# A perceiver layer on one core: the main loop over halves of key blocks written out in full

**Trace summary.** One profiled execution on the slowest core, in us unless ns is written; L12 is line 12 of the kernel. 1 busy time (PEld: TensorE's weight loads), 2 busy tenths in 40 slices (PEclk: granted clock), 3 DMA queues, 4 the chain that ended last, 5 costly groups with the idle time before them and its releaser, 6 DMA issues.

```text
span 2621.6 us, 56193 instructions
## 1 busy us (share of the span) xinstructions
PE 2496.9 (95%) x16506; PEld 1838.8 (70%) x16506; DVE 1839.3 (70%) x3827; ACT 2033.5 (78%) x4945; POOL 416.1 (16%) x402
## 2 busy tenths in 40 slices
PE   4999999999999999999999999999999999999797
PEld 3677777777777677777777777776777777777574
DVE  5777776677676677676676676676677677776355
ACT  1788888888888788788788788887788888888323
POOL 3111121121121121121121121121121111110000
PEclk8999999999999999999999999999999999999898
DMA  4444434434434434433433433443433443443600
GB/s 137 120 107 122 107 90 118 104 90 117 106 93 111 105 92 113 108 95 108 109 97 104 108 96 107 109 100 102 109 99 103 109 102 102 103 104 79 230 5 9
DMA packets 180732, 270.44 MB, mean 103 GB/s; under 512 B 61152, under 2 KB 94432, under 8 KB 173152
## 3 DMA queue, kind: packets, MB, share of 16 engines
q1 hardware_dynamic: 177408, 266.03, 38.4%
q10 hardware_dynamic: 3168, 2.88, 0.3%
HBM read 104.84 MB, written 9.06 MB: 43 GB/s over the span
## 4 chain that ended last, share of the span: by engine, by line
PE 78%; issue 12%; DVE 3%; ACT 3%; DMA 1%; POOL 1%; SPq 1%; ACTq 0%; DVEq 0%; POOLq 0%
PE ps_proj L1086 18%; PE ps_proj L1118 16%; PE ps_tile L1157 15%; PE ps_out L1204 13%; PE ps_unit L1172 12%; ACT ps_tile L620 2%; DVE block_neg_max L829 1%; POOL ctx_lo L551 1%; PE ps_proj L1255 1%; DVE v_sb L811 1%; ACT probs L611 1%; PE ps_out L1304 1%; PE ps_tile L1255 1%; DMA turned_stats<-stats_t 0%; SPq L463 0%
## 5 line engine op out<-in xcount | busy, mean ns | idle before, releaser
L829 DVE TENSOR_REDUCE block_neg_max<-ps_tile 128x1 f32<-128x512 f32 x1568 | 1080.4, 690 | 648.4 <-PE ps_tile L1157 609.0
L611 ACT ACTIVATE probs<-ps_unit 128x512 f32<-128x512 f32 x1568 | 935.9, 598 | 384.9 <-PE ps_unit L1172 270.5
L620 ACT ACTIVATE ps_tile<-ps_tile,block_neg_max 128x512 f32<-128x512 f32 x1568 | 1037.7, 662 | 72.4 <-DVE block_neg_max L829 64.3
L1157 PE MATMUL ps_tile<-k_stack,q_stack 96*128 96x512 f32 x1568 | 674.5, 430 | 65.2 <-ACT ps_tile L620 55.2
L1172 PEld LDWEIGHTS ps_unit<-q_stack,k_stack 98*128 98x128 f32 x3136 | 597.9, 192 | 125.4 <-ACT probs L611 6.6
L1172 PE MATMUL ps_unit<-q_stack,k_stack 98*128 98x256 f32 x3136 | 635.4, 285 | 2.2 <-ACT probs L611 2.2
L1157 PEld LDWEIGHTS ps_tile<-k_stack,q_stack 96*128 96x128 f32 x1568 | 296.2, 189 | 295.5 <-issue 164.8
L1204 PE MATMUL ps_out<-probs,v_sb 128*32 128x256 f32 x6272 | 428.8, 392 | 0.0
L575 POOL TENSOR_TENSOR o_acc<-o_acc,alpha_cols 128x256 f32<-128x256 f32 x196 | 145.6, 763 | 1572.4 <-DMA alpha_cols<-rows 1572.4
L1086 PE MATMUL ps_proj<-ctx_hi,wk_hi 128*128 128x512 f32 x784 | 311.6, 397 | 12.3 <-POOL ctx_lo L551 12.3
L551 POOL TENSOR_TENSOR ctx_lo<-ctx_raw,ctx_hi 128x512 fp32r<-128x512 f32 x196 | 252.7, 1290 | 437.7 <-DVE ctx_hi L693 427.5
(11 more groups left out here) (185 smaller groups left out, 1614.2 us busy)
## 6 DMA issues: line engine op xcount, KB each, us to landing
k_stack<-k_hi SPq DMA_DIRECT2D x784, 128.0 KB, 2.4
ctx_raw<-in_ctx SPq DMA_DIRECT2D x49, 1024.0 KB, 6.2
k_stack<-k_lo SPq DMA_DIRECT2D x392, 128.0 KB, 2.3
alpha_cols<-rows SPq DMA_DIRECT2D x196, 128.0 KB
weight_raw<-in_w_gate_up SPq DMA_DIRECT2D x22, 256.0 KB, 4.3
turned_stats<-stats_t SPq DMA_DIRECT2D x98, 48.0 KB, 1.5
q_stack<-turned_stats SPq DMA_DIRECT2D x196, 8.0 KB, 2.0
integer_weights<-weight_int ACTq DMA_DIRECT2D x22, 128.0 KB, 3.8
```

The costliest lines, as they stand in the source:

```text
L611: nc.scalar.activation(probs[:, (s // 2) % KT, s % 2, :], ps_unit[:, s % 2, :], ACT.Exp).then_inc(unit_exped, 1)
L620: nc.scalar.activation(ps_tile[:, s % 2, :], ps_tile[:, s % 2, :], ACT.Exp, bias=block_neg_max[:, eta, s:s + 1], accum_out=block_sum[:, et ...
L829: nc.vector.tensor_reduce(block_neg_max[:, (r - 1) % 2, s:s + 1], ps_tile[:, s % 2, :], AX.X, ALU.max, negate=True).then_inc(tile_maxed, 1)
L1157: nc.tensor.matmul(ps_tile[:, s % 2, :], q_stack[0:ROWS, head, P * (s % QT):P * (s % QT + 1)], k_stack[back // 2][0:ROWS, head, :], start= ...
```

**Timings so far.**

- median of 3 runs: 2624.09 us
- span of the profiled execution: 2621.6 us
- TensorE (PE) busy: 2496.9 us, 95%
- ScalarE (ACT) busy: 2033.5 us, 78%
- VectorE (DVE) busy: 1839.3 us, 70%
- GpSimd (POOL) busy: 416.1 us, 16%
- instructions with a record: 56193
- mean granted TensorE clock: 0.980
- mean DMA rate: 103 GB/s
- instruction queues q14 and q8: 126 packets, 1.03 MB and 30 packets, 0.49 MB
- chain that ended last: PE 78%, issue 12%, DVE 3%, ACT 3%

**Computes.**

```python
q = (query @ w_q.T).reshape(B, T_q, N_HEADS, HEAD_DIM)
k = (kv_source @ w_k.T).reshape(B, T_kv, N_HEADS, HEAD_DIM)
v = (kv_source @ w_v.T).reshape(B, T_kv, N_HEADS, HEAD_DIM)
attn = jax.nn.softmax(jnp.einsum('bqhd,bkhd->bhqk', q, k) * scale, axis=-1)
out = jnp.einsum('bhqk,bkhd->bqhd', attn, v).reshape(B, T_q, D_MODEL)
...
x = x + _L0_xattn_ref(_layernorm(x, axis=-1), ctx_1024, ...)      # T_q = 256, T_kv = 25088, 16 heads of 32
x = x + _L0_attn_ref(_layernorm(x, axis=-1), ...)
x = x + _L0_ffn_ref(_layernorm(x, axis=-1), ...)
```

**Change tried.** The loop goes. `halves` calls the body 101 times with a plain integer h, on every engine. Every threshold that was computed from the register m is now a constant, and waits whose threshold is a constant of zero or less are left out, as they were in bodies 0 to 7. The order of the engines' work, the buffers and the transfers stay as they were.

```diff
     HALVES = 2 * NB
-
-    ROUNDS = (2, (HALVES - 3) // 4)
     LAST = HALVES + 2
...
         def halves(engine, body):
 
-            for h in range(4 * ROUNDS[0]):
-                body(h, h % 4, h // 4)
-            with engine.Fori(*ROUNDS) as m:
-                for r in range(4):
-                    body(4 * m + r, r, m)
-            for h in range(4 * ROUNDS[1], LAST + 1):
+            for h in range(LAST + 1):
                 body(h, h % 4, h // 4)
```

**Forecast.** The prediction took TensorE to bound the steady stretch, one output group every 5.88 us. Removing 73 us of loop edges from 2624.1 us gave 2551 us, range 2543 to 2568 us, wider upwards for stalls that might return elsewhere.

**After the run.** New time over old: 0.9732, so faster.

The kernel with everything written out takes 2553.76 us, median of four runs (2550.41 to 2553.9), against 2624.1 us before (2620.14 to 2624.84). The ratio is 0.9732, with a 95% interval of 0.9718 to 0.9746: 70.3 us less, where 73 were forecast, and 2.8 us above the predicted 2551.

What follows compares the result with a forecast made beforehand.

Steps and rivals of the forecast that it cites:

- The sum by edges: Across the loop's 20 edges, 320 groups took 1954.75 us against 1881.6 at 5.88 each, so edges cost 73 us.
- The jump is what costs: At the end of every four halves, the change removes the jump back, 20 in all, 3.7 us per edge.
- Waits on registers cost nothing: In the steady stretch, bound by TensorE, register waits and the bodies cost nothing that a constant would win back.
- A straight stream is fetched in time: In the written-out halves, instructions arrive at full pace while other transfers move; TensorE was busy 93.00 of 93 us.
- some four times as many different instructions: In the instruction stream, each engine reads some four times as many different instructions once the loop is written out.
- feared stalls of straight code: Rival: straight code stalls ScalarE twice per four halves, 3.7 us each; 146 us lost, about 2697 us; slower 0.04.

**Why the prediction was right.**

**The main cause: ScalarE alone stood still at each jump back of its loop, and waited for its instructions to be read again.** The loop of four halves ran 21 times and so jumped back 20 times. At 19 of these edges between 330 and 2230 us ScalarE idled 76.7 us in all, 3.8 to 4.5 us each, without waiting for any other engine. TensorE, which bounds the stretch, waited 47.3 us for it. In all 20 cases one packet of 8 KB arrived on the instruction queue that serves ScalarE between the jump and ScalarE's next instruction, which followed 1.0 to 1.35 us later. With the loop on ScalarE alone and the rest written out the kernel took 2622.8 us, as slow as before. With ScalarE alone written out it took 2551.3 us, as fast as with everything written out.

**The sum by edges held.** The forecast took the time of 320 output groups across the 20 edges, 1954.75 us, less 320 times the undisturbed 5.88 us, and had 73 us for the edges. The same 320 groups now take 1883.4 us: 71.3 us were won there, and the kernel as a whole won 70.3. The clock had to be in this sum and was, since it used the distance of groups and not the waits: from the 47.3 us of waits alone the forecast would have come out some 26 us short. At the edge at 1280 us TensorE stands still for 2.54 us and starts again at 1285.8; from 1287 to 1289 us the granted clock is 0.50, and matmuls of 0.40 us are recorded with 0.63. The trace has such a stretch of 3.4 us at 13 of the 19 edges between 330 and 2230 us, which at half the clock is 22 us lost (an estimate from these two numbers). After the change it has none there.

**"The jump is what costs" was right as to the place and too coarse as to the cause.** The forecast charged every edge to the jump and did not say what a jump is expensive for. A jump as such is free here. With ScalarE in a loop of two halves, which jumps back 41 times, the kernel took 2552.3 us and ScalarE had no such gap. In that kernel one store was also moved from ScalarE to SyncE; with the same move and four halves in the loop the kernel took 2623.2 us. What differs is the reading of instructions. From 330 to 2230 us ScalarE's loop of two halves read about 2 instruction packets, its straight stream 43, and its loop of four halves 94 to 96, 5 a round. After a jump of the long loop in the kernel before, 4.4 to 5.0 us passed until the next instruction (2.8 us at the first edge); after one of the short loop, 0.2 us. TensorE's loop, with far more instructions (1439 records a round against ScalarE's 374), was not read again in the loop and went on 0.06 us after each jump.

The Trainium skill, page "Runtime: NRT & Kernel Launch", section "Instruction fetch mechanics", states that an engine holds two blocks of instructions, 512 in all (2048 on TensorE), that fetching ahead is purely sequential, and that a taken branch whose target is not in the window waits for a fetch. The traces agree in kind: a short body is still held, a long one is fetched again while the engine stands, and TensorE has more room. They do not agree in size: ScalarE's body, 374 records, is below 512 and was read again at every jump, while VectorE's, 292 records, was not and went on after 0.25 us. No run here shows where the limit lies, nor whether it is the length of the body or its place against the blocks. The page gives blocks of 16 KiB; here the packets of TensorE's queue have that size (0.49 MB in 30), those of the other queue half of it (1.03 MB in 126), and the measurement decides. Of the 4.62 us between the jump at 1279.7 and the next instruction the packet itself takes 0.47; 2.8 us lie before it and 1.35 behind it, and what fills those no trace shows.

**"Waits on registers cost nothing" was right.** Four engines with computed thresholds and their loops left in place took 2551.3 us, and ScalarE with computed thresholds in the short loop 2552.3 us. Their intervals overlap that of the kernel with constants everywhere (ratios 0.9725, 0.9727 and 0.9732), so the constants bought nothing on the path.

**"A straight stream is fetched in time" was right; "some four times as many different instructions" for each engine held in what was read for TensorE alone.** The bodies written in the program go from 21 to 101. The two instruction queues moved 1.52 MB before and 3.09 MB after, twice as much in all. TensorE's queue went from 0.49 to 2.15 MB, 4.4 times as much, but the other fell from 1.03 to 0.94 MB, since ScalarE's loop, which it served, had been read anew in every round. The feared stalls of straight code did not come: ScalarE has no gap of the kind "issue" from 330 to 2230 us.

**The 2.8 us between forecast and result** lie outside the mechanism. The stretch of 320 groups keeps 1.8 us of small irregularities, some of them short waits for a transfer into the key stack, and the part behind it takes 2.5 us more than in the profile of before. That part is 363.0 us before and 365.5 us after, and 360.7 to 366.7 us in the profiles of the four other kernels, where the two with the long loop on ScalarE alone have 362.8 and 366.7. So those 2.5 us are not shown to come from the change; nothing here tells what they are.

**What to carry to other kernels.**

Look for idle time of the kind "issue" on an engine that is not the bottleneck, at a distance of one round of a loop: it ends up on the bottleneck as a wait, and again as time at the lower clock. In this kernel a loop whose body is short enough to stay at hand cost nothing, with computed thresholds too. To tell such a gap from others, look for the jump itself in the trace and for a packet of the instruction queue between it and the engine's next instruction. Then either shorten the body of the one engine that stalls (two halves in place of four) or write out that engine alone; both gave the whole gain here. Writing out that engine alone also spares the doubled instruction stream: the two queues then moved 1.04 MB, against 3.09 MB with everything written out. The short loop was run only with the other engines written out. To size such a gain, take the time of many rounds less the undisturbed period times their number, and not the sum of the waits.

**What was not expected of the hardware.**

- The engines differ in how long a loop they take for free. TensorE's four halves (1439 records a round) and VectorE's (292) were not read again, and ScalarE's (374) were read again each round, 5 packets of 8 KB, with 3.8 to 4.5 us of standing still.
- The rereading is about double what a straight pass over the same halves needs (94 to 96 packets against 43 from 330 to 2230 us).
- A stall of 2.5 us on TensorE cost 3.8 us of time on average: 19 edges lost 72.2 us with 47.3 us of waits (the first of the 20 edges, before 330 us, lost 1.0 us). Most of the rest, about 22 us, is the 13 stretches of 3.4 us at a granted clock of 0.50 after a restart.
